# Attention and graph layers on 8 cores: another order of loads, splits and value projections in the opening

## What was changed

On the DMA queue the eight copies of the first q stack's high parts go ahead of the load of the value weights, the value bias, the last half of the first adjacency and the second graph's x. VectorE splits all three chunks of x (GpSimd did the third), makes the q and k low parts after one bias tile and not two, and splits the value weights in tile 2. ScalarE rounds the value weights in tile 1. TensorE runs the first graph's value projections in tiles 5 to 10, so group 2's projections move from tiles 8 to 11 to tiles 10 to 13. The value weights are staged in a buffer that the softmax doesn't use.

```diff
-    wv_stage = pT[:, 0, :, :, :].rearrange("p j m q -> p (j m q)")[:, 0:DC * D].rearrange("p (c o) -> p c o", c=DC)
+    wv_stage = y[1][:, 0:DC, :]
...
-    PE_Q = {1: (0, 1, 2), 2: (8, 9, 10), 3: (at(1, 3), at(1, 8), at(1, 9))}
+    PE_Q = {1: (0, 1, 2), 2: (10, 11, 12), 3: (at(1, 3), at(1, 8), at(1, 9))}
...
-    PE_K = {1: (1, 2, 3), 2: (9, 10, 11)} | {G: tuple(at(G - 2, t) for t in (8, 9, 10)) for G in (3, 4, 5)}
+    PE_K = {1: (2, 3, 4), 2: (11, 12, 13)} | {G: tuple(at(G - 2, t) for t in (8, 9, 10)) for G in (3, 4, 5)}
...
-    OUT_K = {G: tiles[-1] + (3 if G == 2 else 1) for G, tiles in PE_K.items()}
+    OUT_K = {G: tiles[-1] + 1 for G, tiles in PE_K.items()}
...
+    PE_V0 = ((5, 5, 6), (6, 7, 7), (8, 8, 9), (9, 9, 10))
+    DVE_V0 = (7, 8, 10, 11)
+    W_V = (1, 2)
...
-        return (ps_t[0], ps_t[1], ps_o, ps_s[2])[n] if u == 0 else ps_w[PE_V[n][0]]
+        return (ps_o, ps_w[0], ps_w[1], ps_o)[n] if u == 0 else ps_w[PE_V[n][0]]
@@ the DMA queue (SyncE)
         load_adj(0, slice(0, 2), adj_first)
-        load_columns(wv_stage, Wv, slice(0, D), wv_staged)
         load_columns(stage1, Wq, slice(P, D), wq_staged[1])
         load_columns(wk_stage, Wk, slice(P, D), wk_staged[1])
-        sp.dma_start(bv_row[:, :], bv.partition_broadcast(P)).then_inc(bv_loaded, 16)
-        load_adj(0, slice(2, NT), adj_loaded[0])
-        sp.wait_ge(x_lo_dve, 2)
-        sp.wait_ge(x_lo, 1)
-        load_xT(1)
         sp.wait_ge(q_hi, 1)
         for place in (0, 2):
             for j in range(HG):
                 sp.dma_start(q_stack[0][place * HD:(place + 1) * HD, j, :].bitcast(F32),
                              q_part[0][j * HD:(j + 1) * HD, :].bitcast(F32)).then_inc(q_stacked, 16)
-        stack(1)
+        load_columns(wv_stage, Wv, slice(0, D), wv_staged)
+        sp.dma_start(bv_row[:, :], bv.partition_broadcast(P)).then_inc(bv_loaded, 16)
+        load_adj(0, slice(2, NT), adj_loaded[0])
+        stack(1, (q_side,))
+        sp.wait_ge(x_lo_dve, DC)
+        load_xT(1)
+        stack(1, (k_side,))
         load_adj(1, slice(0, NT), adj_loaded[1])
         stack(2)
+        sp.wait_ge(wv_lo, 1)
@@ TensorE
-            if T == 2:
-                pe.wait_ge(v_out, NT)
...
+        def first_value(n, part):
+            if n == 0 and part < 2:
+                pe.wait_ge((wv_hi, wv_lo)[part], 1)
+            if part == 0 and n == 1:
+                pe.wait_ge(q_lo, 2)
+            if part == 0 and n == 2:
+                pe.wait_ge(k_lo, 2)
+            if part == 0 and n == 3:
+                pe.wait_ge(v_out, 1)
+            project_v(0, n, part)
...
+            for n, tiles in enumerate(PE_V0):
+                for part in range(3):
+                    if tiles[part] == T:
+                        first_value(n, part)
...
-        pe.wait_ge(wv_hi, 1)
-        pe.wait_ge(wv_lo, 1)
-        for n in range(NT):
-            for part in range(3):
-                project_v(0, n, part)
@@ ScalarE
         part_hi(0, ps_w[0], q_done, bq_col, q_part, q_stacked, q_hi)
-        first_hi(w_v, wv_stage, slice(0, D), 1.0, wv_staged, wv_hi)
+        first_hi(w_q, stage1, slice(P, D), SCALE, wq_staged[1], wq_rest_hi)
         part_hi(0, ps_w[1], k_done, bk_col, k_part, k_stacked, k_hi)
-        first_hi(w_q, stage1, slice(P, D), SCALE, wq_staged[1], wq_rest_hi)
-        first_hi(w_k, wk_stage, slice(P, D), 1.0, wk_staged[1], wk_rest_hi)
         place(0, k_part[0], k_hi, k_stack[0], 0)
         place(0, k_part[1], k_lo, k_stack[0], 2)
+        first_hi(w_k, wk_stage, slice(P, D), 1.0, wk_staged[1], wk_rest_hi)
...
+            if T == W_V[0]:
+                first_hi(w_v, wv_stage, slice(0, D), 1.0, wv_staged, wv_hi)
@@ VectorE
-        split_x(0)
-        split_x(1)
+        for c in range(DC):
+            split_x(c)
...
         first_bias(0)
-        first_bias(1)
-        first_lo(w_v, wv_stage, slice(0, D), 1.0, wv_hi, wv_lo)
         part_lo(0, ps_w[0], q_hi, bq_col, q_part, q_stacked, q_lo)
         place(q_part[1], q_lo, q_stack[0], 1)
         part_lo(0, ps_w[1], k_hi, bk_col, k_part, k_stacked, k_lo)
         place(k_part[0], k_hi, k_stack[0], 1)
         first_lo(w_q, stage1, slice(P, D), SCALE, wq_rest_hi, wq_rest_lo)
-        dve.wait_ge(bv_loaded, 16)
-        for n in range(NT):
-            attention_value(0, n)
         for T in range(TILES):
             G, t = divmod(T, SUBS)
             mask(T)
+            if T == 0:
+                first_bias(1)
+            if T == W_V[1]:
+                first_lo(w_v, wv_stage, slice(0, D), 1.0, wv_hi, wv_lo)
+            if T in DVE_V0:
+                if T == DVE_V0[0]:
+                    dve.wait_ge(bv_loaded, 16)
+                attention_value(0, DVE_V0.index(T))
@@ GpSimd
-        split_x(0, 2)
```

More of the change, by code:

```diff
@@ L335, in load_xT, with stack @@
                 sp.dma_start(x_raw[:, c, :], xT[u][c * P:(c + 1) * P, :]).then_inc(xT_loaded[c], 16)
-        def stack(G):
+        q_side = (q_hi, q_lo, q_part, q_stack, q_stacked, ((0, 2), (1,)))
+        k_side = (k_hi, k_lo, k_part, k_stack, k_stacked, ((0, 1), (2,)))
+        def stack(G, sides=(q_side, k_side)):
             wait(sp, s_done, at(G - 2, 0))
[L341 to L344, removed]
+            for hi, lo, part, stacks, stacked, places in sides:
                 for ready, s in ((hi, 0), (lo, 1)):
@@ L400, in _ @@
             sp.dma_start(dst[:, :], src).then_inc(rows_loaded, 16)
-        sp.wait_ge(x_lo, 1 + DC)
+        sp.wait_ge(x_lo, DC)
         stage_weight(0)
@@ L505, in part_of_q @@
                 wait(pe, normed, G - 3)
+                if G == 2:
+                    pe.wait_ge(v_out, 2)
                 if G == 5:
@@ L510, in part_of_q @@
             if G == 3 and part < 2:
-                pe.wait_ge((x_hi, x_lo)[part], (2 * DC, 1 + DC)[part])
+                pe.wait_ge((x_hi, x_lo)[part], (2 * DC, DC)[part])
             last = project_qk(G, w_q, ps_w[0], part)
@@ L518, in part_of_k @@
                 pe.wait_ge(k_lo, G)
+                if G == 2:
+                    pe.wait_ge(v_out, 3)
                 if G > 2:
@@ L532, in part_of_v @@
             if n == 0 and part != 1:
-                pe.wait_ge((x_hi, None, x_lo)[part], (2 * DC, None, 1 + DC)[part])
+                pe.wait_ge((x_hi, None, x_lo)[part], (2 * DC, None, DC)[part])
             project_v(1, n, part)
+        def first_value(n, part):
[8 more added lines that the diff above has]
+            project_v(0, n, part)
         def share(T):
             G, t = divmod(T, SUBS)
+            for n, tiles in enumerate(PE_V0):
+                for part in range(3):
+                    if tiles[part] == T:
+                        first_value(n, part)
             for n, (_, tiles) in enumerate(PE_V):
@@ L681, in _ @@
             project_qk(0, w, to, 2, order=(0, 2, 1))
-            pe.wait_ge(x_lo_dve, 2)
-            pe.wait_ge(x_lo, 1)
+            pe.wait_ge(x_lo_dve, DC)
             project_qk(0, w, to, 1, order=(0, 2, 1)).then_inc(done, 1)
-        pe.wait_ge(wv_hi, 1)
-        pe.wait_ge(wv_lo, 1)
-        for n in range(NT):
-            for part in range(3):
-                project_v(0, n, part)
         pe.wait_ge(ident_ready, 2)
@@ L980, in mask @@
                 elif t // HG < 2:
-                    dve.wait_ge(first_bias_step, 3 * 2)
+                    dve.wait_ge(first_bias_step, 3 * (t // HG + 1))
                 else:
```

## The computation

```
# x (16, 512, 384), adj (16, 512, 512) float32; 12 heads of 32
q, k, v = (split_heads(x @ W + b) for W, b in ((Wq, bq), (Wk, bk), (Wv, bv)))
scores = einsum('bhqd,bhkd->bhqk', q, k) / sqrt(32) + beta * adj_e
scores = where(adj_e > 0, scores, -9e15)
x = layernorm(x + merge_heads(softmax(scores) @ v))
h = x
for l in range(2):                       # graph layers
    u = (h (h W_left^T)^T on and above the diagonal, h (h W_right^T)^T below it) / sqrt(384)
    e = exp(u) * adj
    h = relu(layer_norm((e / (sum(e) + 1e-10)) @ (h @ W_lin[l].T + b_lin[l]), ln_a[l], ln_b[l]))
out = layernorm(x + h)
```

## Where the time went without the edit

| | before |
|---|---|
| median of 3 executions | 348.82 us (348.49 to 349.01) |
| profiled execution, slowest core | span 345.7 us (all cores 343.1 to 345.7) |
| TensorE (PE) busy | 312.2 us, 90% |
| VectorE (DVE) busy | 244.1 us, 71% |
| ScalarE (ACT) busy | 189.6 us, 55% |
| GpSimd (POOL) busy | 128.0 us, 37% |
| chain that ended last | PE 61%, DVE 19%, issue 6%, ACT 6%, DMA 2% |

### One profiled run, no edit

One profiled execution on the slowest core, in us unless ns is written; L12 is line 12 of the kernel. 1 busy time (PEld: TensorE's weight loads), 2 busy tenths in 40 slices (PEclk: granted clock), 3 DMA queues, 4 the chain that ended last, 5 costly groups with the idle time before them and its releaser, 6 DMA issues.

```text
span 345.7 us, 5651 instructions; the slowest of 8 cores (343.1 to 345.7 us)
## 1 busy us (share of the span) xinstructions
PE 312.2 (90%) x1940; PEld 248.9 (72%) x1940; DVE 244.1 (71%) x574; ACT 189.6 (55%) x392; POOL 128.0 (37%) x133
## 2 busy tenths in 40 slices
PE   1679899999999989999999999998999999999950
PEld 0577657766776756576778969997798897988850
DVE  2695867687768898866756973677654585598786
ACT  4464998778778888787651444137411273123431
POOL 0267027970003430035040448833241032543555
PEclk9998999999999999999999999999999999999995
DMA  6970448496331238100009400200000000000022
GB/s 145 253 194 2 99 100 212 123 289 149 86 90 47 62 78 273 62 2 2 3 2 221 136 0 2 68 2 1 0 2 0 0 3 0 0 2 1 2 91 91
DMA packets 18140, 25.02 MB, mean 72 GB/s; under 512 B 3392, under 2 KB 11072, under 8 KB 18112
## 3 DMA queue, kind: packets, MB, share of 16 engines
q1 hardware_dynamic: 18112, 24.66, 27.2%
HBM read 14.95 MB, written 1.57 MB: 48 GB/s over the span
## 4 chain that ended last, share of the span: by engine, by line
PE 61%; DVE 19%; issue 6%; ACT 6%; DMA 2%; POOL 2%; SPq 1%; POOLq 0%; DVEq 0%
PE bank L603 12%; PE bank L472 10%; PE bank L672 7%; PE bank L465 6%; PE bank L488 6%; PE bank L437 6%; PE bank L628 6%; PE bank L444 4%; PE bank L654 3%; DVE e_row L1090 3%; DMA bias<-in_adj 2%; DVE sm L984 2%; ACT e_row L815 2%; DVE z L1153 1%; DVE e_row L1086 1%
## 5 line engine op out<-in xcount | busy, mean ns | idle before, releaser
L984 DVE CUSTOM_DVE_ANT_0 sm<-bank,bias 128x512 f32<-128x512 f32 x96 | 65.2, 683 | 28.6 <-PE bank L465 27.9
L770 ACT ACTIVATE sm<-sm,least 128x512 f32<-128x512 f32 x96 | 69.4, 723 | 22.8 <-DVE least L984 22.2
L472 PE MATMUL bank<-ident,sm 128*128 128x128 f32 x384 | 57.7, 273 | 3.5 <-DVE pT L993 2.7
L472 PEld LDWEIGHTS bank<-ident,sm 128*128 128x128 f32 x384 | 46.9, 140 | 15.2 <-issue 4.2
L465 PE MATMUL bank<-k_stack,q_stack 96*128 96x512 f32 x96 | 43.7, 455 | 2.9 <-issue 2.9
L437 PE MATMUL bank<-xs,weights 128*128 128x512 f32 x108 | 34.6, 447 | 7.2 <-ACT xs L747 7.2
L778 ACT COPY pT<-bank 128x512 f32<-128x512 f32 x48 | 27.8, 578 | 11.6 <-PE bank L472 11.2
L993 DVE COPY pT<-bank 128x512 f32<-128x512 f32 x48 | 32.9, 685 | 0.0
L603 PE MATMUL bank<-xs,weights 128*128 128x512 f32 x108 | 30.3, 411 | 1.7 <-DVE xs L1055 1.2
L1383 POOL TENSOR_TENSOR e_part<-e_row,e_part 128x512 fp32r<-128x512 f32 x12 | 16.5, 1372 | 40.2 <-ACT e_part L820 40.2
L465 PEld LDWEIGHTS bank<-k_stack,q_stack 96*128 96x128 f32 x96 | 18.2, 190 | 18.2 <-issue 9.8
(11 more groups left out here) (143 smaller groups left out, 578.2 us busy)
## 6 DMA issues: line engine op xcount, KB each, us to landing
q_stack<-q_hi_part SPq DMA_DIRECT2D x48, 64.0 KB, 3.9
k_stack<-k_hi_part SPq DMA_DIRECT2D x40, 64.0 KB, 2.0
aT<-in_adjT SPq DMA_DIRECT2D x2, 1024.0 KB, 8.6
x_raw<-in_xT SPq DMA_DIRECT2D x6, 256.0 KB, 9.5
y<-in_x SPq DMA_DIRECT2D x2, 768.0 KB, 8.8
q_stack<-q_lo_part SPq DMA_DIRECT2D x20, 64.0 KB, 2.2
bias<-in_adj SPq DMA_DIRECT2D x2, 512.0 KB, 10.4
bias<-in_adj SPq DMA_DIRECT2D x1, 1024.0 KB, 8.9
```

Source lines behind the costliest of these rows:

```text
L472: last = nc.tensor.transpose(ps_t[T % 2][:, m * P:(m + 1) * P], sm[:, T % RING, m * P:(m + 1) * P], ident[:, :])
L770: nc.scalar.activation(tile, tile, ACT.Exp, bias=least[:, T % RING:T % RING + 1], scale=-1.0, accum_out=sums[G % 2][:, n, j:j + 1]).then_i ...
L984: nc.vector.tensor_tensor_reduce(out=sm[:, T % RING, :], in0=ps_s[T % 3][:, :], in1=bias[u][:, t // HG, :], scale=1.0, scalar=BIG, op0=ALU ...
```

## On the chip

Faster: a run takes 0.59% less time than it did.

The kernel after takes 347.12 us (median), where 346.9 was predicted, and the kernel before, in the executions beside it, 348.98 us; the ratio is 0.9941, with a 95% interval from 0.9921 to 0.9962. So it is faster by 0.6%, about 2 us. The medians here are of all executions, while the ratios leave out those that another effect of the chip disturbed, so the two can differ a little. The profiled execution has a span of 344.4 us on its slowest core, core 1.

A forecast was written before the change was run, and what follows sets the result against it. TensorE was taken as short of inputs in the opening and the full engine later. Idle time of some 7 us falling to 5 to 6 nets 1 to 2 us: 348.8 - 1.9 = 346.9 us, range 345.2 to 348.9.

The forecast's parts named there:

- core 7's wait of 2.88 us: TensorE's wait after the value matmuls until the first score at 26.67 us, read as the last q stack copies landing.
- Only idle time is won: TensorE's opening: 6.51 us of value matmuls return in tiles 5 to 10; idle some 7 us before, 5 to 6 after.
- the clock loss: Granted clock 0.76 from 28 to 32 us, about 1 us of work, taken as unchanged.
- the 3.31 us: VectorE's time to place the q low part ahead of the first score, as read in the kernel before.
- forecast of 19.7 to 20.5 us: Start of the first score on TensorE, 6 to 7 us earlier, if the q stack copies land by then.
- the 2.86 us of bias and splitting: VectorE's second bias tile and value weight split, 14.19 to 17.05 us, taken out from ahead of the q low part.
- The sum: TensorE's idle time in the opening, some 7 us before against 5 to 6 us after, net 1 to 2 us.
- the predicted 1.9 us: Gain of the whole kernel, expected to reach the end because the rest follows TensorE: 348.8 to 346.9 us.

The follow-up runs named there:

- the fillers: The kernel after with 17 more matmuls, output unread, in TensorE's wait between the last k matmul and the first score; 345.70 us, ratio 0.9938.

## Afterwards

### Why the prediction was right in its time, and which steps missed

**Main cause.** The gain comes from the load order: the eight small copies of the first q stack no longer stand behind 1.5 to 2 MB of loads. With this alone the kernel before went from 348.55 to 345.86 us, ratio 0.9935, where the whole change gives 0.9941. (There the value weights were still loaded ahead of the copies.) With everything but this it was slower than before, ratio 1.0184, about 355 us. Before, the copies landed 7.0 us after their issue on the slowest core, core 7. In three profiles of the kernel before, 24 cores, TensorE sat up to 3.5 us between the first graph's value matmuls and the first score, and on 19 cores the score started 0.09 us behind the last landing. The prediction had read core 7's wait of 2.88 us so, and the landing at 26.58 us, ahead of the score at 26.67, confirms it. With the copies ahead of the loads they land 2.0 us after their issue in the kernel after, and 2.6 us on core 0 with the load order alone. Page "DMA: Bandwidth & Descriptors" of the Trainium skill, section "Anatomy of one DMA", gives a DMA that GpSimd issues a fixed cost of about 2.0 us. The last of these copies in the kernel after, though issued by SyncE, agrees, with 2.03 us from the start of its issue to its landing.

**Only idle time is won.** The prediction said that the value matmuls return in tiles 5 to 10 and that only idle time counts, some 7 us before against 5 to 6 after. That held. Tile 24 of the 96 is the mark here, as behind it TensorE is the full engine on nearly every core. From the last k matmul to tile 24 TensorE idles 7.3 us on core 7 before and 5.1 on core 1 after, 5.7 to 5.9 and 5.2 on the median cores. The first score starts 6.5 us earlier (20.16 us against 26.67 on the two slowest cores; 18.6 to 20.2 on all cores, forecast 19.7 to 20.5), yet tile 24 only 0.3 us earlier on the median core of the first profile of before and 1.6 us on the slowest. PE was busy for 312.1 us as before.

**What the value move gives.** Moving the value projections gave nothing by itself. With the value matmuls left ahead of the loop and the load order changed, the median core reached tile 24 at 59.05 us, with them in tiles 5 to 10 at 59.81 us. In the opening they stand in a wait; taken out of it they leave 5.13 us empty.

**A step that missed: the clock.** The prediction took the clock loss as unchanged and put it at about 1 us, from the 0.76 granted from 28 to 32 us on core 7. The stretch ahead of it lost as much again:

```profile
24.00:28.00 4.00, 1.33 (x3) 1.16 (x4) 3.36 (x7) 0.50 (x1) 3.73 (x4) 0.81 0.10 30
```

So core 7 gave away 0.19 x 4 + 0.24 x 4 = 1.7 us of full speed from 24 to 32 us. After the longer wait the clock was granted at 0.50 from 20 to 24 us and 0.68 from 24 to 28: 0.50 x 4 + 0.32 x 4 = 3.3 us, 1.6 us more than before. With 17 matmuls of no use in the wait the clock stayed at 1.00, and tile 8 and tile 24 started 0.8 us earlier (32.6 us for tile 8 against 33.4); the kernel took 345.7 us, ratio 0.9938, no more than the change itself within the intervals. The rest of the 3.3 us isn't had back, as VectorE with a bias tile and the split of the value weights is then what tiles 4 to 6 wait for. Page "TensorE: Matmul & The Clock Gate" of the Trainium skill, Part 1, says that an array that was idle runs at 1.2 GHz and a busy one at 2.4 GHz; the trace agrees, three projections in 1.28 us behind the wait and in 0.70 us later.

**A step that missed: VectorE.** The prediction worked the first score out from VectorE: q low part at about 14.2 us, placed by 18.3, the k low part at about 19. On core 1 the q low part did start at 14.36, but it was placed by 16.90 and the k low part made by 17.68, as the four placing copies took 1.76 us and not the 3.31 read from before. In the 3.31 us one copy of four took 1.96 us, held up by a GpSimd operation (shown in the last section). What the score then waited for, on 7 of 8 cores, was the landing of the last q copy: seven issues from 13.70 to 18.04 us and 2.03 us to the landing, 20.07. That the forecast of 19.7 to 20.5 us was hit is luck, as the term that was worked out did not set the time. Nor did the 2.86 us of bias and splitting show in the time as far as it was put back: with the second bias tile, the larger part of it, again ahead of the q low part the first score came at 19.0 to 20.2 us, as after, and the kernel took 346.92 us, ratio 0.9944. The other part, the split of the value weights, was not tried.

**A step that rested on one core.** The sum took core 7, which had one of the largest waits: over the 24 cores of three profiles the gap ahead of the first score goes from none to 3.54 us. Nor is the slowest core always the one that waits longest. In the other two profiles of before it had no gap at all, but more low clock than the others, over the value matmuls and again after tile 8 (tile 24 at 62.7 and 63.9 us). A long wait didn't always bring a low clock behind it either: one core waited 3.25 us and ran its first eight tiles at 1.00 in 8.6 us, core 7 waited 2.88 us and took 10.1. And the gain isn't one of slow cores: the average median core gained 1.8 us, as the slowest did. So the predicted 1.9 us, the top of the prediction's own 1 to 2, is near the measured 2 us partly by luck. It left out 1.6 us of clock and 0.5 us that is won far behind the change, and it started from a core with 7.3 us of idle time where the median core had 5.8. Why the average median core before was up to 0.8 us slower than those in the three profiles is open, as only profiled executions have a trace.

**Not from the opening.** On every core of after and of each kernel made from it, 149.9 us pass from the start of tile 95 to that of the last context matmuls; on every core of before and with the load order alone it is 150.3 to 150.5. So some 0.5 us of the 2 us is won far behind the change; the prediction had nothing of it.

### What to carry to other kernels

Put small transfers that the first full-rate work waits for ahead of bulk loads on the queue, and look at their time from issue to landing. Before moving work out of an opening, ask what it was hiding: work that fills a wait costs nothing there, and taking it out leaves an idle engine, here with a lower clock behind it. Where the time is the slowest core's, take a milestone on all cores and the spans of many executions before one core's wait is called the cause.

### What was not expected of the hardware

A VectorE operation that starts just behind one of GpSimd is held up until this one is done. In the kernel before it is one of the four copies that place the q low part, 1.96 us where the others take 0.42 (core 7, VectorE, then GpSimd); on all 8 cores one copy of the four took 1.5 to 2.0 us:

```profile
18.28 1.96 DVE L968 CAST q_stack<-q_lo_part 32x512 fp32r<-32x512 f32 x1
```

```profile
18.01 1.96 POOL L1420 TENSOR_TENSOR weights<-att,weights 128x768 fp32r<-128x768 f32 x1 [6.63 <-ACT weights L824]
```

In the kernel after GpSimd's subtraction comes later and meets another operation. The small bias operation takes 0.49 us alone and 1.93 us in the kernel after, when it starts 0.2 us behind a GpSimd subtraction (VectorE's lines, then GpSimd's, core 1):

```profile
13.23 0.49 DVE L1058 TENSOR_SCALAR bias<-bias,beta_neg 128x512 f32<-128x512 f32 x1
...
22.04 1.93 DVE L1058 TENSOR_SCALAR bias<-bias,beta_neg 128x512 f32<-128x512 f32 x1
```

```profile
21.84 1.85 POOL L1437 TENSOR_TENSOR weights<-att,weights 128x768 fp32r<-128x768 f32 x1 [19.17 <-ACT weights L838]
```

Page "SBUF — State Buffer" of the Trainium skill, section "SBUF: two separate sides", says that the two engines take a shared port pair as an exclusive lock, VectorE where it runs in a two-port mode or has two inputs in SBUF, and that the one that comes second blocks for the whole instruction. The traces agree with such a lock: 18.28 + 1.96 = 20.24 us is just behind GpSimd's end at 19.97, and 22.04 + 1.93 = 23.97 just behind 23.69.

The same effect stands where the 0.5 us behind the loop is won. Counted from tile 95, the six predicated copies ahead of this place start within 0.04 us of each other in both kernels, the seventh starts 0.36 us earlier after, and from the ninth on it is 0.5 us. In the kernel before (core 3) a predicated copy starts just behind a GpSimd operation and takes 1.31 us:

```profile
235.82 0.69 DVE L1055 TENSOR_TENSOR xs<-h_f,xs 128x512 fp32r<-128x512 f32 x1 [1.44 <-ACT h_f L801]
...
237.28 1.28 POOL L1383 TENSOR_TENSOR e_part<-e_row,e_part 128x512 fp32r<-128x512 f32 x1 [1.75 <-ACT e_part L820]
237.41 1.31 DVE L1090 COPY_PREDICATED e_row<-pick_low,e_diag 128x128 f32<-128x128 uint32 x1
```

In the kernel after (core 2) it starts ahead of it and takes 0.30 us:

```profile
235.34 0.69 DVE L1070 TENSOR_TENSOR xs<-h_f,xs 128x512 fp32r<-128x512 f32 x1 [1.08 <-ACT h_f L815]
...
236.93 0.30 DVE L1105 COPY_PREDICATED e_row<-pick_low,e_diag 128x128 f32<-128x128 uint32 x1
...
237.16 1.81 POOL L1401 TENSOR_TENSOR e_part<-e_row,e_part 128x512 fp32r<-128x512 f32 x1 [1.75 <-ACT e_part L834]
```

The subtraction above comes 0.46 us after the end of the h_f operation that it needs in the one (235.36 us) and 0.10 us in the other (235.24 us). On all 8 cores of the kernel after, five such copies take over 1 us and not six as before. Why the subtraction starts sooner is open, and so is how much of the 0.5 us is the copy's.

Last, a stall appears behind tile 24 in the kernels that have any part of the change. On core 1 with the load order alone, 41.6 us pass from tile 24 to tile 48 and not 37.6, and the waits from 66 to 96 us name the copies of group 3:

```profile
ACT q_hi_part L756 <- DMA q_stack<-q_lo_part: 4.1, 1, 4.1
```

Over 37.75 us are 4 cores of 8 there, 2 after, 4 with the fillers, 4 with both bias tiles first, 3 with the load order put back, and none of the 24 before. So something of the gain is lost again on some cores, by 4.0 us at most with the load order alone and by 6.1 us with it put back; why only in these kernels was not found, and the kernel with the load order put back, late in its opening, has it too.
